# A layer of delta-rule attention, linear attention and experts: rows of x in the order (step in block, block)

**Profile.** How to read it: one execution, slowest core, us unless ns; L and a number is a source line. 1 busy time by engine, 2 the same in 40 slices (tenths; PEclk the granted TensorE clock), 3 DMA queues, 4 the chain that set the end, 5 groups by cost and what they waited for, 6 DMA issues and landing times.

```text
span 910.9 us, 17594 instructions
## 1 busy us (share of the span) xinstructions
PE 678.4 (74%) x5488; PEld 540.6 (59%) x5488; DVE 596.6 (66%) x1698; ACT 480.9 (53%) x1270; POOL 469.9 (52%) x494
## 2 busy tenths in 40 slices
PE   5644649898989977787967886794877877781776
PEld 4332428676767756574656745583676656561755
DVE  4699999999999999795654734482644724160314
ACT  4875487979796945475451613452442613340422
POOL 2059997989898999287033033306232243315060
PEclk9876669999999988889787967796878958695997
DMA  5321222131312130103313333233243424242511
GB/s 189 93 64 43 76 57 75 39 91 33 90 36 81 37 93 0 58 1 102 108 60 97 99 91 96 79 105 108 74 119 89 127 70 140 64 129 78 168 47 41
DMA packets 106767, 74.01 MB, mean 81 GB/s; under 512 B 44992, under 2 KB 94656, under 8 KB 106432
## 3 DMA queue, kind: packets, MB, share of 16 engines
q1 hardware_dynamic: 102080, 63.58, 24.6%
q0 software_dynamic: 4608, 9.45, 3.5%
HBM read 45.47 MB, written 27.53 MB: 80 GB/s over the span
## 4 chain that ended last, share of the span: by engine, by line
PE 34%; issue 8%; another core or an unknown queue 7%; ACT 5%; DVE 2%; DMA 1%; SPq 1%; POOL 1%; DVEq 0%; ACTq 0%; POOLq 0%
PE bank L2139 6%; PE bank L2118 5%; PE bank L2011 4%; PE bank L2042 4%; PE bank L1874 2%; ACT prod_mem L1316 2%; PE bank L2109 2%; PE bank L2167 1%; PE bank L2048 1%; PE bank L2062 1%; ACT wv L1356 1%; PE bank L1846 1%; PE bank L1812 1%; PE bank L1824 1%
## 5 line engine op out<-in xcount | busy, mean ns | idle before, releaser
L1846 PE MATMUL bank<-w,hid 128*128 128x128 f32 x768 | 102.3, 290 | 23.9 <-DVE y_even L2730 13.3
L1846 PEld LDWEIGHTS bank<-w,hid 128*128 128x128 f32 x768 | 97.5, 204 | 34.3 <-ACT hid L1184 11.3
L2139 PE MATMUL bank<-w,wv 128*128 x448 | 74.7, 317 | 45.4 <-ACT wv L1356 18.8
L893 POOL TENSOR_TENSOR oq_mem<-hist_mem,q_t 128x384 f32<-128x384 f32 (+1 forms) x96 | 101.5, 1094 | 0.0
L2139 PEld LDWEIGHTS bank<-w,wv 128*128 128x128 f32 x448 | 65.7, 224 | 53.7 <-issue 53.2
L2992 DVE TENSOR_TENSOR hist_mem<-bank,causal 128x1024 f32<-128x1024 f32 x32 | 39.1, 1222 | 86.9 <-PE bank L2011 36.8
L1184 ACT ACTIVATE hid<-bank 128x512 f32<-128x512 f32 x112 | 62.3, 596 | 50.3 <-PE bank L1826 36.0
L976 POOL DMA_INDIRECT qkv<-s_ys,back_at x32 | 30.4, 951 | 92.9 <-DMA s_ys<-q_t 45.9
L961 POOL DMA_INDIRECT s_xs<-xf,row_at x40 | 38.7, 967 | 68.6 <-DVE row_at L3059 43.2
L951 POOL TENSOR_TENSOR x_in<-x_b,bo_rows 128x512 f32<-128x512 f32 x8 | 10.2, 1272 | 114.3 <-DVE oq_mem L3025 27.8
L1824 PE MATMUL bank<-xT_h,w_h 128*128 128x512 f32 x112 | 50.9, 455 | 22.7 <-ACT hid L1184 22.2
(11 more groups left out here) (302 smaller groups left out, 1872.8 us busy)
## 6 DMA issues: line engine op xcount, KB each, us to landing
hid<-in_w SPq DMA_DIRECT2D x72, 128.0 KB
s_qkv<-qkv SPq DMA_DIRECT2D x24, 256.0 KB, 2.6
pin<-s_xs SPq DMA_DIRECT2D x76, 64.0 KB
pin<-s_qkv SPq DMA_DIRECT2D x16, 256.0 KB, 2.8
kk<-in_w SPq DMA_DIRECT2D x30, 128.0 KB
s_ys<-q_p SPq DMA_DIRECT2D x28, 128.0 KB
s_ys<-q_t SPq DMA_DIRECT2D x28, 128.0 KB
s_xs<-zeros SPq DMA_DIRECT2D x40, 64.0 KB
```

Of the source, the lines that this page charges most:

```text
L893: tt(oq[:, :, j, :, 0:HD], s_at, bc(turned[:, n, j], 2, HD), ALU.mult).then_inc(o_part, 1)
L1846: last = nc.tensor.matmul(bank[:, y_bank(e, wide), tokens], hid[:, e % 2, f, tokens], w2[:, e, f], start=(f == 0), stop=(f == FC - 1))
L2139: last = nc.tensor.matmul(bank[:, XB, D * h:D * (h + 1)], hid_tile[p % 2][:, at:at + TILE], w2[:, bass.ds(experts[p][h], 1), f].rearrange( ...
```

**Timings so far.**

- median of 3 runs: 910.15 us (907.82 to 912.59)
- profiled execution: 912.59 us, its span 910.9 us
- busy in the span: PE 74%, DVE 66%, ACT 53%, POOL 52%
- busy from 220 to 260 us (40 us): PE 35.6, DVE 38.2, ACT 34.6, POOL 36.1 us
- granted TensorE clock there: 1.00

**Computes.**

```python
x = x + attn_a(layernorm(x))     # delta rule: conv of 4 taps, silu, l2norm, a scan over time
x = x + ffn(layernorm(x))        # 8 experts, 2 picked for each row
x = x + attn_b(layernorm(x))     # linear attention
x = x + ffn(layernorm(x))        # the same experts

# attn_a, x is (8, 512, 128), 16 heads of 8
y = y + xp[:, k:k + L, :] * w[:, k]                     # _short_conv, k = 0..3, on q, k and v
v_new = (v_t - einsum('bhd,bhdm->bhm', k_t, S)) * b_t   # one step of the scan
S = S + einsum('bhd,bhm->bhdm', k_t, v_new)
o_t = einsum('bhd,bhdm->bhm', q_t, S)
```

**Patch.** Within each chunk and batch, the 64 rows of x are loaded so that position (n, j), step j of block n, lies at 16 j + n instead of 4 n + j, and rows are stored back in the old order. Views of q, k and v by step thus have neighbouring elements instead of elements four apart. xnT holds seven rows of 16 blocks for each batch: three earlier steps ahead of the four of the chunk, so that a tap is an offset by 16. The three earlier rows are filled by a copy within xnT (blocks 0 to 14, `prep_earlier`) and one from the chunk before (the last block). A load of x and a store to the output are two transfers instead of one; the staging copies on ScalarE become five for each half chunk instead of three; the causal mask is loaded in the new order. Some buffers (beta, wo_a, kdot) now lie in the memory that linear attention uses later.

```diff
--- before.py
+++ after.py
@@
-        xnT_h = sb("xnT_h", [128, B, KC - 1 + CH], F32R)
-        xnT_l = sb("xnT_l", [128, B, KC - 1 + CH], F32R)
+        xnT = sb("xnT", [128, 2, B, KC - 1 + BS, NB], F32R)
+        xnT_h, xnT_l = [xnT[:, part].rearrange("p b r n -> p b (r n)") for part in range(2)]
+        xnT_rows = xnT[:].rearrange("p s b r n -> p (s b) r n")
...
-        beta_T = sb("beta_T", [H, NT])
+        phi_mem = sb("phi_mem", [128, 2 * NT])
+        beta_T = phi_mem[0:H, 0:NT]
+        wo_a = phi_mem[:, NT:NT + D]
...
+            def by_block(rows, half):
+
+                return rows[CH * half:CH * half + CH].rearrange("(n j) f -> j n f", j=BS)
+
+            def rows_in(dst, c, loaded):
+                for half in range(2):
+                    sp.dma_start(dst[CH * half:CH * half + CH], by_block(d["x"][c], half)).then_inc(loaded, 16)
+
             def load_x(c):
...
-                sp.dma_start(x_in[:].rearrange("p j d -> p (j d)"), d["x"][c]).then_inc(x_loaded, 16)
+                rows_in(x_in[:].rearrange("p j d -> p (j d)"), c, x_loaded)
...
@@ store_out
-                sp.dma_start(out[dense_route(n) - NCH][:, D * part.start:D * part.stop], x2[:, part].rearrange("p j d -> p (j d)")
-                             ).then_inc(last_stored, 16)
+                for b in range(2):
+                    sp.dma_start(by_block(out[dense_route(n) - NCH], b)[:, :, D * part.start:D * part.stop],
+                                 x2[CH * b:CH * b + CH, part].rearrange("p j d -> p (j d)")).then_inc(last_stored, 16)
...
@@ gpsimd (the same two views on vector)
-            by_step = wv[:].rearrange("p f (n j) -> p f j n", j=BS)
-            k_step = pin[:, 0].rearrange("p d (n j) -> p d j n", j=BS)
-            q_step = q_p[:].rearrange("p d (n j) -> p d j n", j=BS)
-            turned = q_t[:].rearrange("p (n j) d -> p n j d", j=BS)
+            by_step = wv[:].rearrange("p f (j n) -> p f j n", j=BS)
+            k_step = pin[:, 0].rearrange("p d (j n) -> p d j n", j=BS)
+            q_step = q_p[:].rearrange("p d (j n) -> p d j n", j=BS)
+            turned = q_t[:].rearrange("p (j n) d -> p j n d", j=BS)
...
@@ scalar: delta_stage
-                t = slice(HALF * late, HALF * late + HALF)
                 n = slice(NB // 2 * late, NB // 2 * late + NB // 2)
-                nc.scalar.activation(nw[late].rearrange("p n a d j -> p (n a) d j"),
-                                     wv[:, 0:HD, t].rearrange("p d (x j) -> p x d j", j=2), ACT.Copy, scale=-1.0).then_inc(staged, 1)
-                nc.scalar.copy(k_now[late], pin[:, 0, :, t]).then_inc(staged, 1)
-                nc.scalar.copy(prod[:, n, :, :, HD].rearrange("p n a m j -> p (n a) m j"),
-                               wv[:, HD:2 * HD, t].rearrange("p m (x j) -> p x m j", j=2)).then_inc(staged, 1)
+                steps = wv[:].rearrange("p f (a j n) -> p a n f j", a=BS // 2, j=2)
+                for a in range(BS // 2):
+                    last = nc.scalar.activation(nw[late][:, :, a], steps[:, a, n, 0:HD], ACT.Copy, scale=-1.0)
+                last.then_inc(staged, 1)
+                nc.scalar.copy(k_now[late].rearrange("p d (n j) -> p d n j", j=BS),
+                               pin[:, 0].rearrange("p d (j n) -> p d n j", j=BS)[:, :, n]).then_inc(staged, 1)
+                for a in range(BS // 2):
+                    last = nc.scalar.copy(prod[:, n, a, :, HD], steps[:, a, n, HD:2 * HD])
+                last.then_inc(staged, 1)
 
             def prep_xnT(c, first=False, tb=KB):
...
                 if not first:
-                    for x in (xnT_h, xnT_l):
-                        nc.scalar.copy(x[:, :, 0:KC - 1], x[:, :, CH:CH + KC - 1]).then_inc(halo_kept, 1)
+                    nc.scalar.copy(xnT_rows[:, :, 0:KC - 1, 0], xnT_rows[:, :, BS:, NB - 1]).then_inc(halo_kept, 1)
                     act.wait_ge(halo_kept, 2 * c)
-                nc.scalar.copy(xnT_h[:, :, KC - 1:], bank[:, tb, :].rearrange("p (b t) -> p b t", b=B)
+                nc.scalar.copy(xnT_h[:, :, (KC - 1) * NB:], bank[:, tb, :].rearrange("p (b t) -> p b t", b=B)
                                ).then_inc(xnT_ready, 1)
+
+            def prep_earlier(c):
+
+                act.wait_ge(xnT_rest, c + 1)
+                nc.scalar.copy(xnT_rows[:, :, 0:KC - 1, 1:], xnT_rows[:, :, BS:, 0:NB - 1]).then_inc(halo_kept, 1)
...
@@ scalar: step1
                 if far:
                     xn_centre(c + 1)
+                if prep:
+                    prep_earlier(c)
                 if moe:
                     moe_scale(n, 1, wide=False)
...
@@ scalar: before the first step
             prep_xnT(0, first=True, tb=TB)
             first_rstd(1)
             taps_round(1)
+            prep_earlier(0)
             taps_round(2)
...
             prep_xnT(1, tb=TB)
             first_norm(0, 1)
+            prep_earlier(1)
             w1_round()
...
@@ tensor: prep_project (first_project has the same waits and slices)
                 if z == 0:
-                    pe.wait_ge(xnT_ready, c + 1)
                     pe.wait_ge(xnT_rest, c + 1)
+                    pe.wait_ge(halo_kept, 2 * c + 1)
...
                 split_matmul(bank[:, (QB, KB, QB)[z], :],
-                             [(KC * z + k, slice(k, k + CH)) for k in range(KC)]).then_inc(projected, 1)
+                             [(KC * z + k, slice(NB * k, NB * k + CH)) for k in range(KC)]).then_inc(projected, 1)
...
@@ vector
-                red(o_p[:, :, BS * first:BS * end].rearrange("p m t -> p t m"),
+                red(o_p[:].rearrange("p m (j n) -> p n j m", j=BS)[:, first:end],
```

More of the change, by code:

```diff
@@ L99, in build @@
         wtap_l = sb("wtap_l", [128, 3 * KC + 1, D], F32R)
-        wo_a = sb("wo_a", [128, D])
         onorm = sb("onorm", [128, 1])
@@ L136, in build @@
         pin = sb("pin", [128, 2, HD, CH])
-        beta_p = sb("beta_p", [128, CH])
+        beta_p = phi_mem[:, NT + D:NT + D + CH]
         q_p = sb("q_p", [128, HD, CH])
@@ L141, in build @@
         kk = sb("kk", [128, HD, PAIRS, NB])
-        kdot = sb("kdot", [128, PAIRS, NB])
+        kdot = phi_mem[:, NT + D + CH:NT + D + CH + PAIRS * NB].rearrange("p (k n) -> p k n", k=PAIRS)
         wv_part = sb("wv_part", [128, 2 * HD, BS - 1, NB])
@@ L173, in build @@
         beaten = sb("beaten", [128, J, E * E + E])
+        causal_rows = beaten[:, 0, 0:CH]
         above = beaten[:, :, 0:E * E].rearrange("p j (e f) -> p j e f", e=E)
@@ L193, in build @@
         x_keep = x_in
-        phi_min = sb("phi_min", [128, 2, NT])
+        phi_min = phi_mem[:].rearrange("p (r t) -> p r t", r=2)
         phi_k = sb("phi_k", [128, B, 2, CH])
@@ L367, in build @@
         WEIGHTS = [(w1, d["w1"]), (wo_a[:], d["wo_a"]), (onorm[:], d["onorm"]), (wg[:], d["wg"]),
-                   (w2[:], d["w2"]), (causal[:], d["causal"]),
+                   (w2[:], d["w2"])] + [(causal_rows[CH * half:CH * half + CH], d["causal"][0:CH].rearrange("(n j) t -> j n t", j=BS))
+                                        for half in range(2)] + [
                    (state_mask[:], d["state_mask"]), (head_mask[:], d["head_mask"]), (wqk_b[:], d["wqk_b"]),
@@ L507, in load_xr @@
                     sp.wait_ge(added, added_to)
-                sp.dma_start(x_r[:].rearrange("p j d -> p (j d)"), d["x"][c]).then_inc(xr_loaded, 16)
+                rows_in(x_r[:].rearrange("p j d -> p (j d)"), c, xr_loaded)
             def heads_out(c):
@@ L542, in _ @@
             sp.dma_start(wtap[:, 0:KC], d["conv"][:, 0:KC]).then_inc(taps_loaded[2], 16)
-            sp.dma_start(x_b[:].rearrange("p j d -> p (j d)"), d["x"][1]).then_inc(xb_loaded, 16)
+            rows_in(x_b[:].rearrange("p j d -> p (j d)"), 1, xb_loaded)
             sp.dma_start(ident[:], d["ident"]).then_inc(prep_loaded, 16)
@@ L595, in _ @@
             sp.wait_ge(v_stored, 16 * NCH)
-            sp.dma_start(qkv[:, 2], d["x"][NCH - 1]).then_inc(xr_loaded, 16)
+            rows_in(qkv[:, 2], NCH - 1, xr_loaded)
             def pads(g):
@@ L652, in store_sparse @@
                 else:
-                    sp.dma_start(out[r - NCH], at).then_inc(out_stored, 16)
+                    for b in range(2):
+                        sp.dma_start(by_block(out[r - NCH], b), at[CH * b:CH * b + CH]).then_inc(out_stored, 16)
             load_mid(1)
@@ L790, in _ @@
             sp.wait_ge(x2_stored, 16 * N1)
-            sp.wait_ge(last_stored, 2 * 16 * (len(DENSE) - N1))
-            sp.wait_ge(out_stored, 16 * len([r for r in SPARSE if r >= NCH]))
+            sp.wait_ge(last_stored, 2 * 2 * 16 * (len(DENSE) - N1))
+            sp.wait_ge(out_stored, 2 * 16 * len([r for r in SPARSE if r >= NCH]))
         @block.gpsimd
@@ L798, in _ @@
             nc.gpsimd.memset(one_col[:], 1.0).then_inc(go, 1)
-            nc.gpsimd.memset(xnT_h[:, :, 0:KC - 1].bitcast(F32), 0.0).then_inc(pool_ready, 1)
-            nc.gpsimd.memset(xnT_l[:, :, 0:KC - 1].bitcast(F32), 0.0).then_inc(pool_ready, 1)
```

(38 more changed lines are left out.)

**Predicted.** The prediction took VectorE to set the pace in the delta stage, fed by a TensorE and ScalarE loop with next to no reserve. It added 12 us of stalls and about 3 us at the start: 910 + 15 = 925 us, range 910 to 937.

**Effect.** New time over old: 1.0557, so slower.

| | before | after |
|---|---|---|
| median | 910.9 us (907.64 to 914.99) | 961.02 us (955.09 to 967.16) |
| ratio to before | | 1.0557, 95% interval 1.052 to 1.0594 |
| span of the profiled execution | 910.9 us | 961.3 us |
| busy PE, DVE, ACT, POOL (us) | 678.4, 596.6, 480.9, 469.9 | 685.6, 594.3, 499.7, 442.1 |

A forecast was written before the change was run, and what follows sets the result against it.

The forecast's parts named there:

- the sign: Whole kernel: predicted slower, 925 us against 910 us; chances slower 0.74, same 0.13, faster 0.13.
- VectorE sets the pace of the first 400 us, and GpSimd's gain is worth nothing: Delta stage: VectorE busy 38.2 of 40 us, not waiting for GpSimd; GpSimd's 3 to 4 us saved per chunk counts nothing.
- The first projection waits for a copy queued behind the centring: Steps that prepare and run experts: TensorE starts at about 191.7 instead of 187.69 us, behind a copy of 0.83 us.
- The stall costs 3 us in each of four steps, 12 us: Four steps that prepare and run experts: 4 us stall each, 1 us absorbed, 4 x 3 = 12 us.
- Doubled transfers of x and split staging copies count as nothing: Loads of x and ScalarE's staging copies: the doubled transfers and split copies were counted as nothing.
- About 3 us at the start: Kernel start: projection moves from 11.35 to 13.45 us, 2.1 us, plus a second copy, 0.83 us; about 3 us.
- The way to the other side, about 905 us: Stall fits ScalarE's and TensorE's existing waits, GpSimd's lighter load removes VectorE's: about 905 us; chance of faster 0.13.

**Why the forecast had the sign and one of two causes, but a third of the size.**

The kernel took 961.0 us where 925 us was predicted, with a range of 910 to 937 us; before it took 910.9 us. The slowdown has two main causes, and each was undone by itself. One is the copy of earlier rows, which TensorE's projection now waits for and which ScalarE reaches only after centring the next x. The other is that x and the output are transferred in halves and block order. With the copy moved ahead of the centring in ScalarE's list, the kernel fell from 1.056 to 1.025 of the time before; with x and the output transferred as before, to 1.024; with both, to 1.005 (1.0005 to 1.0095). With the transfers as before, the positions are permuted in what is computed, so these runs price the transfers only.

1. *VectorE sets the pace of the first 400 us, and GpSimd's gain is worth nothing.* For GpSimd this held. Its busy time fell by 27.8 us, one of its instructions on 512 elements from 1572 to 1275 ns. Before, VectorE waited 7.6 us in all from 60 to 360 us, none of it for GpSimd. What GpSimd gained it waited: from 60 us to the end of step 6, its waits for VectorE came to 16.3 us before, 62.0 us with the change, and still 41.0 us with the copy moved ahead. But in the steps that grew most, VectorE no longer set the pace: over three of them it waited 17.1 us for experts' outputs, and 0.4 us with the copy moved ahead.

2. *The first projection waits for a copy queued behind the centring.* The mechanism was right. The copy took 0.78 us (0.83 us was estimated), and TensorE waited 3.7 us for it in each of three steps (4 us was estimated).

3. *The stall costs 3 us in each of four steps, 12 us.* This term was mis-sized. The waits for the copy themselves came to 12.5 us: 3.75, 3.70, 3.70 and, in the last step that prepares, 1.37 us, since that has no next x to centre. But these steps grew by 6.0, 8.3, 9.9 and 3.2 us, 27.4 us in all, and moving the copy took 19.1 us of the first three's 24.2 us back. The forecast took the stall as a shift of the work behind it, and even took 1 us off. In the step that grew by 9.9 us, the first projection came 13.4 us after the step's start, not 7.1 us: 3.7 us of these 6.3 us were the wait for the copy, 1.8 us the experts' matmuls ahead of it, over which the granted clock was 0.50 from 260.5 to 263 us, and 0.9 us the head of the step, where ScalarE's staging copies took 1.84 us instead of 0.95 us. Then the projection itself ran at a granted clock of 0.50 instead of 1.00, 5.3 us instead of 2.9 us. Behind it ScalarE waited 7.81 us for the next expert's output, where it had waited 1.82 us.

4. *Doubled transfers of x and split staging copies count as nothing.* For the transfers this was the step that failed outright: a term put at nothing without a reason. Each load became two transfers of 64 rows whose source pattern has four as its outer dimension. They landed late: the first statistics started at 7.41 us instead of 4.28 us, the recurrence 6.7 us later than with the transfers as before, the last stores took 7.6 us instead of 2.2 us, and split stores ahead of it in the queue, whose two halves SyncE took up to 2.9 us to issue, kept a tile's store back until ScalarE waited 5.9 us. With halves in natural order the issue took 1.1 to 1.2 us there and that wait was gone. With the transfers as before, and nothing else undone, the profiled span fell by 20.7 us. For the staging copies the price at their full length is open: cut up in the kernel before, so that a half takes 1.24 us instead of 0.95 us, they cost 0.3% (-0.01% to 0.66%); the 1.84 us of the changed kernel were not put into it. TensorE's wait for ScalarE at the head of a step grew with them, from 1.35 us to 1.64 us with the 1.24 us, and it was 2.20 us in the changed kernel. With the copy moved ahead, the clock fell to 0.50 behind that wait in one of the three steps, which took 49.5 us, and in the next it did not; what decides it is not shown.

5. *About 3 us at the start.* The copies there cost about that: with x transferred as before, the first projection began at 14.23 us, 2.9 us later than before, and the recurrence at 55.65 us, 2.6 us later; the longer staging copies are in the second number. The other 6.7 us of the 9.3 us by which the recurrence came late are the transfers of point 4.

6. *The way to the other side, about 905 us.* It needed the stall to fit into waits that were there and GpSimd's lighter load to remove waits of VectorE. Neither came about: even with both causes undone, the new order of rows was no faster than the kernel before.

Of the order of the rows, it is the outer dimension of four that lands late, not that rows are no neighbours: with the permutation turned round, so that the outer dimension is 16 and the rows of the inner one lie 16 apart, the first statistics started at 5.30 us and 4.1 us remained at the end, as with halves in natural order (5.67 and 4.2 us). In the first 8 us, the 16 DMA engines were busy 0.50 of the time and moved 137 GB/s with an outer dimension of 4, and 0.66 and 191 GB/s with 16. The Trainium skill gives a rule for this, on the page "DMA: Bandwidth & Descriptors", in the section "Why a DMA increments its semaphore by 16 and not by 1": a transfer is shared out over the largest number of engines, up to 16, that divides the size of the slowest dimension of both its sides. By that rule a transfer in block order has four engines and the turned one sixteen; the trace agrees with it, by those two shares and rates, though these are of all transfers together and do not count the engines of one.

**What to carry to other kernels.**

When a producer on a full, in-order engine gets a new step that another engine waits for, what counts is its place in the list, not its 0.8 us: put it right behind its last input. Then add up not only the wait but what the waiting engine does behind it, and at which clock: here waits of 12.5 us went with steps 27.4 us longer. Before a transfer is rearranged, look at the outermost dimension of its pattern on both sides; here a four cost several microseconds at each end of the program, where nothing hid them. Faster work on an engine that nobody waits for brought no time here; count it as zero and look at what the new layout asks of the others.

**What the runs showed of the hardware that was not expected.**

- A stall of TensorE cost more than its length: after it was busy 1.90 of 5.50 us and waited 3.70 us, the granted clock was 0.50 over the next 5.50 us, and twelve matmuls took 5.3 us instead of 2.9 us. With the copy moved ahead, the clock over the projection was 1.00.
- The clock does not follow the length of the last wait alone: behind the same wait of 2.20 us for ScalarE, an expert's sixteen matmuls took 2.71 us with the clock falling to 0.50 in the changed kernel, and 2.05 us at 1.00 in the same step with the copy moved ahead.
- Two transfers of 64 rows each were done later than one of 128 rows with the same bytes: with natural order and the same edits elsewhere, 4.2 us against 2.2 us remained at the end.
- On GpSimd, elements four apart in both inputs cost 1667 ns for 384 elements, contiguous ones 1000 ns, 1.67 times less; on the solve the same step gave 1572 against 1275 ns, 1.23 times. The Trainium skill, on the page "GPSIMD Engine Reference", section "Performance pitfalls for Q7 kernels", puts reads with a step of over 8 bytes at about 2.9 cycles an element instead of 1.9, half as much again; the rows here lie on either side of that.
